# An adaLN transformer block on eight cores: one transfer for the modulation weights, h in two passes by blocks, gates between the first scores

### Which function is being tuned?

```python
mod = (silu(c) @ wmod).reshape(4, 6, 1, 256)
sa, ca, ga, sb, cb, gb = (mod[:, i] for i in range(6))
ga = (2 * (ga >= 0) - 1) * maximum(abs(ga), 0.25)      # gb likewise
h = layernorm(x) * (1 + ca) + sa
x = x + ga * attn(h)   # rmsnorm, qkv, rope, blocked causal softmax, w_o, residual, rmsnorm, gated MLP, residual
h = layernorm(x) * (1 + cb) + sb
x = x + gb * ffn(h)    # gated MLP plus routed LoRA experts
```

### Which lines change?

The weights of scale and shift come in one contiguous transfer instead of two halves, and those of gates and the second modulation in one transfer behind the masks instead of three. The "1 +" of the scale is added by a matmul of 1/128 with ones into the same PSUM bank. h is (x - mean) * scale, then * rstd + shift, and statistics, transposes and copies go by blocks. The row of gates moves from behind the transposes to before and after the first scores; the values of block 0 move behind those scores, and the values of block 1 stand where filler matmuls were. The high parts of the late rotary step come before two maxima, and the load of `w_down` comes before the second chunk of split weights.

```diff
--- before.py
+++ after.py
@@ -70,7 +70,8 @@
 CHUNKS = list(zip([0] + _ends[:-1], _ends))
 
 
-MOD_SCALE, MOD_SHIFT, MOD_G, TURNED, WARM, N_T, QK_0, K_FIRST, V_BANK, ACC, T_BANK = 0, 4, 1, 0, 2, 3, 4, 2, 6, 6, 7
+MOD_SCALE, MOD_SHIFT, MOD_G, TURNED, WARM, QK_0, K_FIRST, V_BANK, ACC, T_BANK = 0, 4, 7, 0, 2, 4, 2, 6, 6, 7
+N_T = (3, T_BANK)
 X_T, ROUTE, LORA_A, Y_BANK, Z_BANK, PICK_BANK = ((6, 6), (1, 4)), 5, 7, (6, 7), (7, 0), (6, 7)
 
 O_BANK, UP_BANK, DOWN_BANK = (T_BANK, 4), (0, 2), (5, 4)
@@ -81,12 +82,11 @@
 PAIRS = GQ // 2
 SCORE_COLS = 6 * SIDE
 
-QUERIES_T = ((N_T, 0), (TURNED, 0))
-KEYS_T = ((T_BANK, 0), (WARM, 0)), ((TURNED, D), (WARM, 0))
-WARM_STEPS = (14, 4)
+QUERIES_T = ((N_T[0], 0), (TURNED, 0))
+KEYS_T = ((V_BANK, 0), (WARM, 0)), ((TURNED, D), (WARM, 0))
+WARM_STEPS = (11, 3)
 
 IDLE, IDLE_STEPS = (2, 3, 3), (3, 4, 3)
-TURNED_IDLE, TURNED_STEPS = 1, 3
 SIXTH_IDLE, SIXTH_STEPS = 4, 3
 MOD_COLS = (3, 3, 3, 0)
 
@@ -181,6 +181,7 @@
 
         proj = y[:].rearrange("p b d -> p (b d)")
         key_copy = rope_b[:, 0, 0:P]
+        unit_rows = hidden[:].rearrange("p b m s -> p (b m s)")[:, 0:P + D]
 
         wide_queries = q_wide[:].rearrange("p i j k s -> p (i j k s)")
         h2_hi, h2_lo = [wide_queries[:, i * KT * T:(i + 1) * KT * T].rearrange("p (k s) -> p k s", k=KT) for i in range(2)]
@@ -232,8 +233,7 @@
 
 
         x_loaded, const_loaded, mask_loaded = signal("x_loaded"), signal("const_loaded"), signal("mask_loaded")
-        mod_a_loaded = [signal(f"mod_a_loaded{i}") for i in range(KT)]
-        gates_loaded, cols_loaded = [signal(f"gates_loaded{i}") for i in range(KT)], signal("cols_loaded")
+        mod_a_loaded, mod_b_loaded = signal("mod_a_loaded"), signal("mod_b_loaded")
         qk_loaded, v_loaded, o_loaded = signal("qk_loaded"), signal("v_loaded"), signal("o_loaded")
         up_loaded, down_loaded = signal("up_loaded"), signal("down_loaded")
         bd_loaded, r_loaded = signal("bd_loaded"), signal("r_loaded")
@@ -261,6 +261,7 @@
         s1_ready, max_done = signal("s1_ready"), signal("max_done")
         qst_ready = signal("qst_ready")
         q_spread_act, q_spread_dve = signal("q_spread_act"), signal("q_spread_dve")
+        unit_set = signal("unit_set")
         selected, ones_set, padded = signal("selected"), signal("ones_set"), signal("padded")
         late_q_copied, late_hi_done = signal("late_q_copied"), signal("late_hi_done")
         cosines_done, h2_late_hi = signal("cosines_done"), signal("h2_late_hi")
@@ -308,16 +309,13 @@
 
             sp.dma_start(x_sb[:], x).then_inc(x_loaded, 16)
             sp.dma_start(const[:], consts).then_inc(const_loaded, 16)
-            for kt in range(KT):
-                sp.dma_start(wm_a[:, kt], wmod_a[:, kt]).then_inc(mod_a_loaded[kt], 16)
-            for kt in range(KT):
-                sp.dma_start(wm_b[:, kt, 0:2 * D], wmod_b[:, kt, 0:2 * D]).then_inc(gates_loaded[kt], 16)
+            sp.dma_start(wm_a[:], wmod_a).then_inc(mod_a_loaded, 16)
             sp.dma_start(w_qk[:], wqk).then_inc(qk_loaded, 16)
             sp.dma_start(w_v[:], wv).then_inc(v_loaded, 16)
-            sp.dma_start(wm_b[:, :, 2 * D:], wmod_b[:, :, 2 * D:]).then_inc(cols_loaded, 16)
             sp.dma_start(mask[:], masks).then_inc(mask_loaded, 16)
             sp.dma_start(mask_crossed[0:SIDE], masks[SIDE:P, 1]).then_inc(mask_loaded, 16)
             sp.dma_start(mask_crossed[SIDE:P], masks[0:SIDE, 1]).then_inc(mask_loaded, 16)
+            sp.dma_start(wm_b[:], wmod_b).then_inc(mod_b_loaded, 16)
 
             def load_chunk(c):
                 first, end = CHUNKS[c]
@@ -344,11 +342,11 @@
                         .then_inc(chunk_loaded[c], 16)
 
             load_chunk(0)
+            sp.dma_start(w_down[:], wdown).then_inc(down_loaded, 16)
             load_chunk(1)
             sp.dma_start(w_o[:], wo).then_inc(o_loaded, 16)
             sp.dma_start(w_up[:], wup).then_inc(up_loaded, 16)
             load_lora_chunk(2)
-            sp.dma_start(w_down[:], wdown).then_inc(down_loaded, 16)
             sp.dma_start(w_r[:], wr).then_inc(r_loaded, 16)
             load_down_chunk(3, D)
             load_down_chunk(4, ER)
@@ -375,8 +373,6 @@
                 last.then_inc(chunk_lo[c], 1)
 
             nc.gpsimd.memset(minus_half[:], -0.5).then_inc(pool_set, 1)
-            pool.wait_ge(pool_set, 1)
-            inverse_root(0, 0, NB, 1)
             nc.gpsimd.memset(k_st_t[:, :, :, MROW:KS].bitcast(F32), 1.0).then_inc(pool_set, 1)
             nc.gpsimd.memset(v_wide[:], 0.0).then_inc(pool_set, 1)
             pad = sum(ON_CHIP["bg"])
@@ -384,7 +380,10 @@
             pool.wait_ge(const_loaded, 16)
             nc.gpsimd.tensor_tensor(select[:, 0:2], head[:, 0:2], head[:, 2:4], ALU.add).then_inc(selected, 1)
             nc.gpsimd.tensor_tensor(select[:, 2:4], head[:, 0:4:2], head[:, 1:4:2], ALU.add).then_inc(selected, 1)
-            inverse_root(1, 0, NB, 1)
+            pool.wait_ge(pool_set, 1)
+            inverse_root(0, 0, NB, 1)
+            for b in range(NB):
+                inverse_root(1, b, 1, b + 1)
 
             pool.wait_ge(proj_copied, 1)
             heads = proj.rearrange("p (h d) -> p h d", d=HD)
@@ -486,8 +485,8 @@
                 nc.scalar.copy(q_high[:, 0], queries_t(0)).then_inc(q_copied, 1)
 
             def values_spread(b, sides=(0, 1)):
-                act.wait_ge(v_ready, NB)
-                act.wait_ge(rstd_ready[1], 1)
+                act.wait_ge(v_ready, b + 1)
+                act.wait_ge(rstd_ready[1], b + 1)
 
                 act.wait_ge(pool_set, 3)
                 flat = v_wide[:, b * HALVES:(b + 1) * HALVES].rearrange("p u j k x c -> p (u j k x c)")
@@ -538,14 +537,13 @@
                                          ACT.Identity,
                                          scale=con("ffn_w")[:, kt:kt + 1]).then_inc(n2_copied, 1)
 
-            act.wait_ge(nt_ready, 1)
-            for kt in range(KT):
-                nc.scalar.activation(n_t[:, kt], bank[:, N_T, kt * T:(kt + 1) * T], ACT.Identity,
-                                     scale=con("attn_w")[:, kt:kt + 1]).then_inc(n_copied, 1)
-            act.wait_ge(mod_ready, 3)
-            nc.scalar.copy(gates[:].rearrange("p g d -> p (g d)"), bank[:, MOD_G, :]).then_inc(gates_copied, 1)
+            for b in range(NB):
+                act.wait_ge(nt_ready, b + 1)
+                for kt in range(KT):
+                    nc.scalar.activation(n_t[:, kt, b * P:(b + 1) * P], bank[:, N_T[b], kt * P:(kt + 1) * P], ACT.Identity,
+                                         scale=con("attn_w")[:, kt:kt + 1]).then_inc(n_copied, 1)
             act.wait_ge(qk_ready, 3)
-            act.wait_ge(rstd_ready[1], 1)
+            act.wait_ge(rstd_ready[1], 2)
             nc.scalar.activation(proj, bank[:, QK_0 + 1, :], ACT.Identity, scale=rstd[:, 1, 1:2]).then_inc(proj_copied, 1)
 
             act.wait_ge(rope_done, 1)
@@ -553,6 +551,8 @@
             nc.scalar.copy(key_copy, keys_t(0, 1)).then_inc(key_copied, 1)
             queries_copied()
             rope_highs()
+            act.wait_ge(mod_ready, 3)
+            nc.scalar.copy(gates[:].rearrange("p g d -> p (g d)"), bank[:, MOD_G, :]).then_inc(gates_copied, 1)
             keys_split(0)
             values_spread(0, (0,))
             queries_spread(0)
@@ -684,28 +684,28 @@
                 side = slice(gq % 2 * SIDE, (gq % 2 + 1) * SIDE)
                 last = nc.vector.memset(ones_wide[side, gq // 2, gq * HD:(gq + 1) * HD], 1.0)
             last.then_inc(ones_set, 1)
+            nc.vector.memset(unit_rows[:, 0:P], 1.0 / P).then_inc(unit_set, 1)
+            nc.vector.memset(unit_rows[:, P:], 1.0).then_inc(unit_set, 1)
             dve.wait_ge(x_loaded, 16)
             for b in range(NB):
                 n = mean_and_var(0, b, x_sb[:, b])
             after(n)
             add_eps(0, 0, NB)
+            dve.wait_ge(mod_ready, 1)
+            for b in range(NB):
+                n = step(nc.vector.scalar_tensor_tensor(xhat[:, b], x_sb[:, b], mean_var[:, 0, b, 0:1], bank[:, MOD_SCALE, 0:D],
+                                                        ALU.subtract, ALU.mult))
+            dve.wait_ge(mod_ready, 2)
             dve.wait_ge(rstd_ready[0], 1)
             for b in range(NB):
-                n = step(normalised(xhat[:, b], x_sb[:, b], 0, b))
-            after(n)
-            dve.wait_ge(mod_ready, 1)
-            for b in range(NB):
-                n = step(nc.vector.scalar_tensor_tensor(h[:, b], bank[:, MOD_SCALE, 0:D], 1.0, xhat[:, b], ALU.add, ALU.mult))
-            dve.wait_ge(mod_ready, 2)
-            for b in range(NB):
                 after(n - NB + 1 + b)
-                nc.vector.tensor_tensor(h[:, b], h[:, b], bank[:, MOD_SHIFT, 0:D], ALU.add).then_inc(h_done, 1)
+                nc.vector.scalar_tensor_tensor(h[:, b], xhat[:, b], rstd[:, 0, b:b + 1], bank[:, MOD_SHIFT, 0:D],
+                                               ALU.mult, ALU.add).then_inc(h_done, 1)
 
             for b in range(NB):
```

(48 more changed lines are left out.)

### What did one profiled run look like?

One profiled execution on the slowest core, in us unless ns is written; L12 is line 12 of the kernel. 1 busy time (PEld: TensorE's weight loads), 2 busy tenths in 40 slices (PEclk: granted clock), 3 DMA queues, 4 the chain that ended last, 5 costly groups with the idle time before them and its releaser, 6 DMA issues.

```text
span 96.7 us, 2319 instructions; the slowest of 8 cores (95.8 to 96.7 us)
## 1 busy us (share of the span) xinstructions
PE 87.9 (91%) x894; PEld 76.5 (79%) x894; DVE 67.0 (69%) x159; ACT 54.0 (56%) x105; POOL 46.1 (48%) x79
## 2 busy tenths in 40 slices
PE   3995999969999998999999999979999999999960
PEld 3993779654875867879898898869997999998850
DVE  1059929699868299883445595759879789888630
ACT  5070140828799999707713526887147876876000
POOL 1039020699499929998967994399100000000000
PEclk9999999999999999999999999999999999999999
DMA  2779898999998100000000000000000000000003
GB/s 36 229 208 344 238 253 291 306 340 296 332 324 274 52 4 10 0 7 3 0 0 0 7 0 0 0 0 0 7 0 0 0 0 0 7 0 0 3 0 108
DMA packets 3931, 8.90 MB, mean 92 GB/s; under 512 B 720, under 2 KB 1616, under 8 KB 3792
## 3 DMA queue, kind: packets, MB, share of 16 engines
q1 hardware_dynamic: 3920, 8.75, 29.7%
HBM read 8.49 MB, written 0.26 MB: 90 GB/s over the span
## 4 chain that ended last, share of the span: by engine, by line
PE 49%; DVE 21%; POOL 8%; DMA 7%; issue 7%; ACT 3%; SPq 1%; DVEq 1%; ACTq 0%
DMA wm_a<-in_wmod_a 7%; DVE v_wide L930 7%; DVE k_split L936 5%; PE bank L1143 5%; PE bank L1123 4%; PE bank L1077 4%; PE bank L986 3%; PE bank L1028 3%; POOL rstd L365 3%; PE bank L1308 3%; PE bank L1310 3%; PE bank L1309 3%; PE bank L1101 2%; PE bank L1184 2%; PE bank L1059 2%
## 5 line engine op out<-in xcount | busy, mean ns | idle before, releaser
L374 POOL TENSOR_TENSOR w_lo<-w_raw,w_hi 128x128 fp32r<-128x128 f32 x38 | 16.3, 466 | 2.3 <-ACT w_hi L474 1.8
L986 PE MATMUL bank<-ones_wide 128*128 128x128 f32 x68 | 11.2, 323 | 1.5 <-DVE ones_wide L685 1.5
L986 PEld LDWEIGHTS bank<-ones_wide 128*128 128x128 f32 x68 | 10.3, 234 | 1.8 <-DVE ones_wide L685 1.5
L365 POOL TENSOR_TENSOR rstd<-var_eps,minus_half 128x1 f32<-128x1 f32 (+1 forms) x6 | 5.1, 858 | 13.1 <-DVE var_eps L666 8.1
L770 DVE TENSOR_REDUCE q_st_t<-bank 128x8 fp32r<-128x1024 f32 x8 | 9.4, 1215 | 0.4 <-PE bank L1101 0.4
L625 ACT CAST k_split<-v_wide 128x256 fp32r<-128x256 f32 (+1 forms) x16 | 6.5, 407 | 5.2 <-DVE v_wide L930 5.2
L930 DVE TENSOR_TENSOR v_wide<-v_wide,bank 128x256 f32<-128x256 f32 (+1 forms) x18 | 7.4, 420 | 1.6 <-ACT v_wide L618 0.3
L526 ACT ACTIVATE prob<-bank 128x768 f32<-128x768 f32 x8 | 6.3, 810 | 3.5 <-PE bank L1123 3.4
L1257 PEld LDWEIGHTS bank<-n_t,w_up 128*128 128x128 f32 x64 | 7.5, 192 | 0.5 <-issue 0.3
L1257 PE MATMUL bank<-n_t,w_up 128*128 128x128 f32 x64 | 7.8, 277 | 0.0
L474 ACT CAST w_hi<-w_raw 128x768 fp32r<-128x768 f32 (+2 forms) x6 | 7.0, 1191 | 0.9 <-POOL w_raw L428 0.9
(11 more groups left out here) (180 smaller groups left out, 245.4 us busy)
## 6 DMA issues: line engine op xcount, KB each, us to landing
w_up<-in_wup SPq DMA_DIRECT2D x1, 1024.0 KB, 17.0
w_raw<-in_wsplit SPq DMA_DIRECT2D x1, 896.0 KB, 12.0
w_raw<-in_wsplit SPq DMA_DIRECT2D x1, 768.0 KB, 13.6
w_raw<-in_wsplit SPq DMA_DIRECT2D x1, 640.0 KB, 14.3
wm_a<-in_wmod_a SPq DMA_DIRECT2D x2, 256.0 KB, 5.3
wm_b<-in_wmod_b SPq DMA_DIRECT2D x2, 256.0 KB, 7.1
w_qk<-in_wqk SPq DMA_DIRECT2D x1, 512.0 KB, 8.0
wm_b<-in_wmod_b SPq DMA_DIRECT2D x1, 512.0 KB, 10.2
```

The lines of the kernel that those rows point to most:

```text
L365: nc.gpsimd.tensor_tensor(rstd[:, norm, first:first + count], var_eps[:, norm, first:first + count], minus_half[:, 0:count], ALU.pow).then ...
L374: last = nc.gpsimd.tensor_tensor(w_lo[:, cols], w_raw[:, cols], w_hi[:, cols].bitcast(F32), ALU.subtract)
L986: matmul(bank[:, where, 0:P], idle, idle, start=True, stop=True)
```

### How fast was the old version?

| what | value |
|---|---|
| median of 3 runs | 98.22 us (97.92 to 98.24) |
| profiled execution, span of the slowest core | 96.7 us (cores from 95.8 to 96.7) |
| PE busy | 87.9 us (91%) |
| VectorE busy | 67.0 us (69%) |
| ScalarE busy | 54.0 us (56%) |
| GpSimd busy | 46.1 us (48%) |
| granted TensorE clock | 1.000 on every core |
| DMA moved | 8.90 MB in 3931 packets |

### What was predicted before the run?

The prediction took one serial chain, from the modulation weights' landing to the first projections, to bound the kernel up to there; terms 0 - 1.2 - 0.1 + 0.3 gave -1.0 us, so 97.2 us, range 96.2 to 98.2.

### Did it help?

Run time went up by 1.5%.

The kernel after takes 99.78 us (median of 4 runs, 99.62 to 100.25) where the kernel before takes 98.14 us (97.92 to 98.24): a ratio of 1.0154, interval 1.0115 to 1.0193. On a second chip it was 99.39 against 98.29 us (medians of 10 and 25 runs), a ratio of 1.0072, interval 1.0028 to 1.0115. Forecast was 97.2 us, and faster.

A forecast was written before the change was run, and what follows sets the result against it.

The forecast's parts named there:

- full throughout, so busy time there is real time: Up to the first projections, TensorE's granted clock was taken as full, so busy time counted as real time; no cost given.
- The way to the other side: Weights land no earlier, GpSimd's late work gives nothing back, moved gates copy holds up first stack: about 98.6 us; slower 0.11.
- The gates taken from between transposes and projections: Between transposes and projections: without the 1.72 us row of gates, the step falls from 2.33 us to near 1.1, gaining 1.2.
- The landing: Modulation weights ahead of the first matmuls: landing about 0.9 us earlier, near 8.1; called the weakest term.
- The exposed matmuls: Modulation, behind the single landing: all eight matmul instructions come after it instead of the last four, about 1.1 us more.
- the shorter passes over h: Between last modulation matmul and first transpose: first pass runs under the shift matmuls, the step shrinking from 0.82 us to 0.7.
- The gates and values around the first scores: Around first scores: gate matmuls and block 0's values move one for one, the second gate matmul filling idle time; 0.1 gained.
- The values of block 1 for fillers: Later on PE: block 1's values, 0.96 us, replace filler of 0.67, losing 0.3 us.
- one chain: Up to the first projections: modulation weights at 8.96 us, PE multiplies, DVE forms h, PE turns it, ScalarE copies, projections at 13.28.

### Why was the prediction wrong?

**Main cause.** The change makes PE wait idle for one transfer with fewer filler matmuls ahead, and TensorE's granted clock can then fall to 0.50 (1.2 GHz): in the profiled run it did on core 0, from about 9 to 12 us. That core's mean clock was 0.981, and in 12 of 14 runs of the kernel after one to three cores had one of 0.979 to 0.983. The eight modulation matmuls take 3.63 us there against 1.96 us on a core that kept the full clock. From the first modulation matmul to the end of the core, the core with the low clock took 89.2 us (97.9 - 8.65) and the other seven 87.6 to 87.9 us: about 1.6 us lost, none of it given back, and the slowest core sets the time. That is the size of the whole measured loss (99.78 against 98.14 us).

With 16 fillers instead of 11 and nothing else changed, the kernel fell from 99.39 to 98.35 us; with the weights in two transfers again, each multiplied as it lands, to 97.90 us (before: 98.29). In the other direction, the kernel before with 11 fillers and the matmuls held until both halves had landed showed the low clock on five cores of eight; of the four cores (4 to 7) whose clock nothing else lowered, the three with the fall ended at 98.0 to 98.3 us and the fourth at 95.4. How much of it is due to the fewer fillers (11 for 14) and how much to the merged wait isn't separated: either one put right was enough.

**The step that failed.** The prediction priced the longer wait at its matmuls alone, 1.1 us, and took TensorE's clock as "full throughout, so busy time there is real time". That was read off the kernel before and carried over to a kernel that waits otherwise; what the low clock costs was put at nothing, without a reason, and it is the 1.6 us above. Without it the gain of 1.0 us still isn't there: the kernel is level with the one before (98.35 us with 16 fillers; 98.00 and 98.46 us in the two runs of the kernel after that kept the clock), because three smaller terms were mis-sized too.

The way to the other side that the prediction named, 98.6 us, was a landing hardly earlier and a first stack held up. Both came true in kind, and they are why the kernel at full clock isn't faster. Its number was in part luck: 98.2 + 1.1 - 1.3 is 98.0 us, and the rest wasn't worked out. It had no low clock in it.

The Trainium skill, TensorE: Matmul & The Clock Gate, section What's actually happening, states that the throttled state is the default and activity releases it. Apart from four cores that stood at 0.81 for a stretch in some executions, the traces agree in part: the granted clock fell to 0.50 only behind a wait of PE (1.86 to 2.97 us) or after its last matmul. No run here shows it as the state at the start, as every span begins at 1.00. The length of the wait alone doesn't decide it: 2.43 us on core 2 of the kernel after left the clock at 1.00 and 2.18 us on core 0 didn't, nor did 2.02 us on core 0 of the kernel before lower it. One fall stays open: with 16 fillers and the late copies moved back, one of those four cores stood at 0.50 from 25 to 31 us while PE was busy.

**Why no 1.0 us gain is left without the low clock.** The prediction's terms, for a core with a late landing that set the time before (core 4) and for the same core of the kernel after in an execution at full clock (98.46 us, on the second chip), from timelines of PE:

| step | forecast | before | after |
|---|---|---|---|
| start of the matmuls behind the last landing | 0.9 earlier | 9.00 | 8.69 (0.3 earlier) |
| from there to the transposes of h | +1.1 - 0.1 | 1.95 | 2.54 (+0.6) |
| transposes to projections | -1.2 | 2.33 | 0.99 (-1.3) |
| projections to queries of block 0 turned | 0 | 4.06 | 4.13 (+0.1) |
| to the stack of queries of unit 0 | -0.1 | 5.44 | 6.01 (+0.6) |
| to the turning of block 1's rows | 0 | 3.92 | 4.24 (+0.3) |
| to the stack of queries of unit 1 | +0.3 | 1.32 | 1.31 (0) |

Lines behind it, the kernel before and then the kernel after:

```profile
20.56 0.46 PE L1059 MATMUL bank<-ident_r,k_st_t 128*100 128x128 f32 x4 [0.90 <-issue]
...
22.78 0.49 PE L1059 MATMUL bank<-ident_r,q_st_t 128*100 128x128 f32 x4
...
28.02 0.45 PE L1059 MATMUL bank<-ident_r,q_st_t 128*100 128x128 f32 x4
```

```profile
8.69 1.96 PE L998 MATMUL bank<-wm_a,act_c 128*128 128x256 f32 x8 [1.60 <-DMA wm_a<-in_wmod_a]
...
20.46 0.45 PE L1056 MATMUL bank<-ident_r,k_st_t 128*100 128x128 f32 x4
...
22.36 0.46 PE L1056 MATMUL bank<-ident_r,q_st_t 128*100 128x128 f32 x4 [0.68 <-ACT k_split L511]
...
27.91 0.50 PE L1056 MATMUL bank<-ident_r,q_st_t 128*100 128x128 f32 x4
```

- The gates taken from between transposes and projections: right, 1.34 us gained.
- The landing: mis-sized. Near 8.1 us was forecast for the core that set the time. In five executions with one transfer of 512 KB (two of the kernel after, three with 16 fillers) the latest of the eight cores began its modulation matmuls at 8.69 to 9.05 us; with two of 256 KB in the new order the last four began at 8.59 and 8.70 us at the latest, and in the kernel before at 9.11. So these traces show no earlier landing from the merge.
- The exposed matmuls: the mechanism was right, and smaller than said. Eight take 1.96 us where four took 1.13, so +0.8, and the shorter passes over h behind them give back 0.2.
- The gates and values around the first scores: said to gain 0.1, they cost 0.6 us. The queries of block 0 are turned at 17.34 us before and 16.35 after, so the stack of keys of unit 0 comes 4.11 us behind them instead of 3.22: the second gate row and the values of block 0 (1.12 and 1.05 us) now stand ahead of it, in a gap of 0.90 us. The stack of queries then waits 0.68 us for ScalarE's copy of the keys' stack, where the values of block 1 stood before.
- The late high parts ahead of two maxima: not priced at all, 0.3 us lost. Put back alone they gave 0.35 us.
- The values of block 1 for fillers: said to cost 0.3, cost nothing. From their start to the stack of queries of unit 1 they take 0.82 us (27.09 to 27.91), and the fillers with the rest of the wait took 0.86 (27.16 to 28.02).

Summed from the last landing to the last row of the table, the path was 19.02 us before and 19.22 us after, so 0.1 of the 0.3 us of the landing is left, and both cores end at 96.7 us. With the weights in two transfers in the new order (second chip, core 1, 8.70 to 27.43 us) it was 18.73 us: 0.5 us less than with one transfer, which fits that kernel's 97.90 against 98.35 us.

The prediction also took one chain for the kernel's, read on core 4. Core 5 of the kernel before ended at the same 96.7 us on another chain: both halves of the modulation weights were there by 6.88 us, and its projections waited for `w_qk` until 13.20 us.

```profile
13.20 3.84 PE L1028 MATMUL bank<-w_qk,n_t 128*128 128x128 f32 x32 [0.43 <-DMA w_qk<-in_wqk]
```

Cores 1, 2 and 7 waited for `w_qk` too. The change issues this transfer at 2.1 us instead of 3.5, ahead of the gate weights, and no core of the kernel after waits for it. There the change does pay: from the first modulation matmul to the end core 1 went from 89.1 us (96.5 - 7.36) to 87.6 us (95.4 - 7.79), and core 5 from 89.8 to 87.7. On the cores where the second half came late and needed four instructions it was 87.3 to 87.7 us before, and 87.6 to 87.9 us after on all cores at full clock. So the medians of the cores fell, and the time, set by the core with the latest landing, didn't.

### What carries over to other kernels?

A change that makes one engine wait longer for a transfer has to be priced with the clock that the wait may cost: look at TensorE's idle time ahead of the landing on every core, and keep either fillers or a part of the work in it. Here more fillers gave 1.0 us and the work split over two landings 1.5 us. Where the slowest of several cores sets the time, price the step on the core with the latest landing; a gain on the median core says little, and a loss that meets one to three cores of eight per run is the whole result. A chain read on one core isn't the chain of all: two cores can end together on different transfers. A merge of two transfers gives up work that used to run between their landings, 0.5 us here.

### What wasn't expected of the hardware

- **The same program, two times.** The kernel after took 98.00 and 98.46 us in two runs and 99.26 to 100.37 us in eight, by whether some core had a mean clock of 0.979 to 0.983. The Trainium skill, TensorE: Matmul & The Clock Gate, section What's actually happening, calls the time at which the clock rises at a kernel's start variable from run to run. No run here shows that rise; what varies here from run to run is whether, and on which cores, the clock falls behind a wait.
- **A copy of VectorE three and a half times as long.** Behind the new order, the copy into k_st_t took 1.50 us instead of 0.42, on every core looked at. VectorE, then GpSimd, on core 0 after:

```profile
24.07 0.43 DVE L741 CAST q_st_t<-rope_a 128x512 fp32r<-128x512 f32 x1
24.41 1.50 DVE L741 CAST k_st_t<-rope_a 128x512 fp32r<-128x512 f32 x1
```

```profile
24.22 1.41 POOL L406 TENSOR_TENSOR gate_abs<-gate_sign,gates 128x512 f32<-128x512 f32 x1
25.58 0.92 POOL L410 TENSOR_TENSOR q_st_t<-rope_a,q_st_t 128x256 fp32r<-128x256 f32 x1
```

  The copy ends 0.28 us after GpSimd's product of the gates, which itself took 1.41 us instead of 1.27. With the copies behind the maxima, where GpSimd stood idle waiting for them, they took 0.42 us each (core 5):

```profile
24.47 0.42 DVE L741 CAST q_st_t<-rope_a 128x512 fp32r<-128x512 f32 x1
24.80 0.42 DVE L741 CAST k_st_t<-rope_a 128x512 fp32r<-128x512 f32 x1
```

```profile
22.28 1.27 POOL L406 TENSOR_TENSOR gate_abs<-gate_sign,gates 128x512 f32<-128x512 f32 x1
24.96 0.84 POOL L410 TENSOR_TENSOR q_st_t<-rope_a,q_st_t 128x256 fp32r<-128x256 f32 x1 [1.42 <-DVE q_st_t L741]
```

  The Trainium skill, SBUF — State Buffer, section SBUF: two separate sides, says of the port pair that VectorE and GpSimd share: "The shared pair is an **exclusive lock**, not a bandwidth split". The two timelines agree, and a subtraction that both kernels have does too: on core 4 of the kernel before the one into k_st_t took 1.20 us where its like into q_st_t took 0.54, and it ended 0.28 us after GpSimd's product into k_wide. Not every instruction of GpSimd does this: beside its sign of the gates (a TENSOR_SCALAR of 1.93 us) two additions of VectorE took 0.74 us together, and like ones with GpSimd idle 0.42 each. No run took GpSimd's product away with the order kept, so that it is this lock is argued, not shown.
